# Four graph layers on one core: the first layer's weighted sum one group later, the second layer's mask and maximum in one instruction, and a new order

## What was changed

In layer 0 `apply_rel` of a group moves into the next group, between the two halves of its projections, with a new order on VectorE and ScalarE; ScalarE normalises two groups ahead instead of one. The splits of layer 1's weights, made in one go after group 0, are spread over groups 2 to 4, and the constants that VectorE makes before group 0 are made in group 1. In layer 1 `mask_scores` and `max_scores` become one instruction for each 128 x 128 block of scores, eight (and their readouts) in place of two for each graph. The transposes of a group's first probabilities move from the next group's projections to the end of the group itself, the output projection is done in two parts, and the q and k projections and GpSimd's scaling have a new order. Layers 2 and 3 are as they were; where layer 2 begins, a few calls move with layer 1.

```diff
--- before.py
+++ after.py
@@ -272,33 +272,38 @@
             pe.wait_ge(su_dve, 1)
 
 
-            def l0(g, first):
+            def l0(g, setup=None):
+
+                first = isinstance(g, int) and g == 0
                 pe.wait_ge(hi_ready, g + 1)
                 proj_t(0, m_hi, m_lo, "hi")
+                if not first:
+                    apply_rel(g - 1, 0)
                 pe.wait_ge(lo_ready, g + 1)
                 proj_t(0, m_hi, m_lo, "lo").then_inc(S("g_done"), 1)
-                if first:
-                    pe.wait_ge(su_dve, 2)
-                else:
-                    pe.wait_ge(S("fin0"), g)
-                v0(0)
+                if not first:
+                    turn(g + 1, 5)
+                    apply_rel(g - 1, 1)
+                if setup:
+                    setup()
                 pe.wait_ge(S("gt_ready"), g + 1)
                 for b in range(GB):
                     for c in range(C):
                         m = pe.matmul(ps[:, 4, nodes(b)], h_t[:, c, nodes(b)], buf_a[:, c, nodes(b)],
                                       start=(c == 0), stop=(c == C - 1))
                 m.then_inc(S("rel_done"), 1)
+                if first:
+                    pe.wait_ge(su_dve, 2)
+                else:
+                    pe.wait_ge(S("fin0"), g)
+                v0(0)
+                if first:
+                    turn(1, 5)
                 v0(1)
-                turn(g + 1, 5)
-                pe.wait_ge(S("rel_lo_ready"), g + 1)
-                pe.wait_ge(S("v_lo_ready"), 2 * g + 1)
-                apply_rel(0)
                 pe.wait_ge(S("rel2_ready"), g + 1)
                 for k in range(GB):
                     m = pe.matmul(ps[:, 7, k:k + 1], rel2[:, nodes(k)], ones[:, 0:1], start=True, stop=True)
                 m.then_inc(S("nrm_done"), 1)
-                pe.wait_ge(S("v_lo_ready"), 2 * g + 2)
-                apply_rel(1).then_inc(S("out0_done"), 1)
 
             def v0(half):
 
@@ -306,24 +311,32 @@
                     m = proj_n(half_bank(2, b), (h_hi, h_lo), nodes(b), v0_hi, v0_lo)
                 m.then_inc(S("v_done"), 1)
 
-            def apply_rel(half):
+            def apply_rel(g, half):
+                if half == 0:
+                    pe.wait_ge(S("rel_lo_ready"), g + 1)
+                pe.wait_ge(S("v_lo_ready"), 2 * g + half + 1)
                 for b in (2 * half, 2 * half + 1):
                     cols = slice(b * D, (b + 1) * D)
                     for i, (r, v) in enumerate(((rel_hi, v_hi), (rel_hi, v_lo), (rel_lo, v_hi))):
                         m = pe.matmul(half_bank(2, b), r[:, nodes(b)], v[:, cols], start=(i == 0), stop=(i == 2),
                                       skip_group_check=True)
-                return m
-
...
+            for g in range(3):
+                l0(g)
+            l0(3, turn_adj)
+            with pe.Fori(4, G) as g:
+                l0(g)
 
 
             def project_f(bank, f, w_hi, w_lo, name):
@@ -341,11 +354,16 @@
                     pe.wait_ge(S("masked"), 4 * g)
                 pe.wait_ge(hi_ready, g + G + 1)
                 pe.wait_ge(lo_ready, g + G + 1)
+                project_f(0, 1, q1_hi, q1_lo, "q_done")
                 if isinstance(g, int) and g == 0:
+                    project_f(0, 0, q1_hi, q1_lo, "q_done")
+                    apply_rel(G - 1, 0)
+                    apply_rel(G - 1, 1)
                     pe.wait_ge(S("fin0"), G)
                 for f in range(C):
                     project_f(2, f, k1_hi, k1_lo, "k_done")
-                    project_f(0, f, q1_hi, q1_lo, "q_done")
+                if not (isinstance(g, int) and g == 0):
+                    project_f(0, 0, q1_hi, q1_lo, "q_done")
 
             def scores(g, half):
 
@@ -388,14 +406,14 @@
                                           pr_t[:, C * b2 + f, r, :], start=True, stop=True)
                 m.then_inc(S("pv_done"), 1)
 
-            def project_o(p):
+            def project_o(p, b2, last):
 
                 pe.wait_ge(S("o_lo_ready"), p + 1)
                 if not (isinstance(p, int) and p == 0):
                     pe.wait_ge(S("fin1"), p)
-                for b2 in range(PB):
-                    m = proj_n(half_bank(7, b2), (o_hi, o_lo), nodes(b2), o1_hi, o1_lo)
-                m.then_inc(S("y_done"), 1)
+                m = proj_n(half_bank(7, b2), (o_hi, o_lo), nodes(b2), o1_hi, o1_lo)
+                if last:
+                    m.then_inc(S("y_done"), 1)
 
             def v1(g):
 
@@ -412,21 +430,24 @@
             def l1(g, first_o):
 
                 project_qk(g)
-                pe.wait_ge(S("v1_ready"), g)
-                turn_p(0, 2 * g - 2, 0)
+                turn_p(0, 2 * g - 2, 1)
                 scores(g, 0)
-                turn_p(0, 2 * g - 2, 1)
                 if first_o:
-                    project_o(2 * g - 3)
+                    project_o(2 * g - 3, 1, False)
                 apply_p(0, 2 * g - 2)
                 pe.wait_ge(S("pt_ready"), 8 * g - 4)
                 turn_p(1, 2 * g - 1, 0)
+                if first_o:
+                    project_o(2 * g - 3, 0, True)
                 turn_next(g)
                 turn_p(1, 2 * g - 1, 1)
+                project_o(2 * g - 2, 1, False)
                 scores(g, 1)
                 v1(g)
-                project_o(2 * g - 2)
                 apply_p(1, 2 * g - 1)
+                project_o(2 * g - 2, 0, True)
+                pe.wait_ge(S("v1_ready"), g + 1)
+                turn_p(0, 2 * g, 0)
 
             pe.wait_ge(su_lo, 1)
             project_qk(0)
@@ -434,6 +455,8 @@
             turn_next(0)
             scores(0, 1)
             v1(0)
+            pe.wait_ge(S("v1_ready"), 1)
+            turn_p(0, 0, 0)
             l1(1, False)
             with pe.Fori(2, G) as g:
                 l1(g, True)
@@ -603,21 +628,22 @@
             split(m_hi[:], m_lo[:], ps[:, 0:2, 0:D]).then_inc(su_dve, 1)
             hi_part(0)
             lo_part(0)
+            stats(1, 1, x_in, 32)
             split(v0_hi[:], v0_lo[:], ps[:, 2:4, 0:D]).then_inc(su_dve, 1)
-            stats(1, 1, x_in, 32)
-            dve.wait_ge(w_in2, 16 * len(loads2))
...
@@ -631,21 +657,9 @@
                 dve.tensor_tensor(v_lo[:, cols], ps[:, 2 + half, :], f32(v_hi[:, cols]), ALU.subtract)\
                    .then_inc(S("v_lo_ready"), 1)
 
...
+            def out0(g, between=None):
+
                 v_lo_part(g, 1)
-                hi_part(g + 1)
-                dve.wait_ge(S("nrm_done"), g + 1)
-                dve.tensor_copy(nrm[:], ps[:, 7, 0:GB]).then_inc(S("nrm_ready"), 1)
-                lo_part(g + 1)
                 if between:
                     between()
                 dve.wait_ge(S("out0_done"), g + 1)
@@ -655,11 +669,37 @@
                                                  rnrm[:, b:b + 1], xg(g, b, 1), ALU.mult, ALU.add)
                 i.then_inc(S("fin0"), 1)
 
-            l0(0, (2, x_in, 48), setup_adj)
-            with dve.Fori(1, G - 2) as g:
+            def l0(g, stats_args, between=None):
+                if not (isinstance(g, int) and g == 0):
+                    out0(g - 1, between)
+                dve.wait_ge(S("rel_done"), g + 1)
+                dve.tensor_tensor(rel[:].rearrange("p (b n) -> p b n", b=GB),
+                                  ps[:, 4, :].rearrange("p (b n) -> p b n", b=GB),
+                                  bc(adj_n[:], GB), ALU.mult).then_inc(S("rel_ready"), 1)
+                stats(g + 2, *stats_args)
+                if not (isinstance(g, int) and g == 0):
+                    dve.wait_ge(S("v_done"), 2 * g + 2)
+                    hi_part(g + 1)
+                v_lo_part(g, 0)
+                dve.wait_ge(S("rel_hi_ready"), g + 1)
+                dve.tensor_tensor(rel_lo, rel[:], f32(rel_hi), ALU.subtract).then_inc(S("rel_lo_ready"), 1)
+                if not (isinstance(g, int) and g == 0):
+                    lo_part(g + 1)
+                dve.wait_ge(S("nrm_done"), g + 1)
+                dve.tensor_copy(nrm[:], ps[:, 7, 0:GB]).then_inc(S("nrm_ready"), 1)
+                if isinstance(g, int) and g == 0:
+                    hi_part(1)
+                    lo_part(1)
+
+            l0(0, (2, x_in, 48))
+            l0(1, (3, x_in, 64), setup_vectors)
+            l0(2, (4, x_in, 80))
+            l0(3, (5, x_in, 96), setup_adj)
+            with dve.Fori(4, G - 2) as g:
                 l0(g, (g + 2, x_in, g * 16 + 48))
             l0(G - 2, (0, S("fin0"), 1))
             l0(G - 1, (1, S("fin0"), 2))
+            out0(G - 1)
 
 
             for c in range(C):
@@ -673,19 +713,16 @@
             def mask_scores(g, half, b2):
 
                 p = 2 * g + half
-                dve.wait_ge(S("s_done"), p + 1)
                 if not (isinstance(g, int) and p < 1):
                     dve.wait_ge(S("shifted"), 2 * p + b2 - 1)
-                dve.tensor_tensor(sc[:, b2], ps[:, 0:R, b2 * C * N:(b2 + 1) * C * N].rearrange(
-                    "p r (f n) -> p r f n", f=C),
```

(187 more changed lines are left out.)

## What the kernel has to compute

```python
h = jnp.maximum(_layernorm(x), 0.0)          # ahead of each layer
# layer 0
q, k, v = h @ Wq.T, h @ Wk.T, h @ Wv.T
rel = adj.T[None] * einsum('bnd,bmd->bnm', q, k)
x = x + einsum('bnm,bmd->bnd', rel / norm(rel, axis=2, keepdims=True), v)
# layer 1: 8 heads of 32
s = einsum('bqhd,bkhd->bhqk', h @ Wq + bq, h @ Wk + bk) / sqrt(32) + (1 - adj) * -1e9
x = x + einsum('bhqk,bkhd->bqhd', softmax(s), h @ Wv + bv).reshape(b, n, d) @ Wo + bo
# layer 2: graph attention, leaky_relu(s1 + s2) * adj, softmax, elu(att @ h + beta * h)
# layer 3: (D^-1/2 adj D^-1/2) @ (h @ W) + bias
```

## Where the time went without the edit

| what | before |
|---|---|
| time, median of 3 (lowest to highest) | 811.26 us (809.85 to 811.79) |
| the profiled execution: time; span | 811.56 us; 809.7 us |
| busy over the span: TensorE, VectorE, ScalarE, GpSimd | 720.5, 664.1, 529.2, 502.0 us |
| layer 0, 100 to 150 us: TensorE, VectorE busy | 47.48, 34.41 of 50 us |
| layer 1, 300 to 350 us: TensorE, VectorE, GpSimd busy | 47.51, 46.80, 42.65 of 50 us |
| layer 0 to 1: TensorE busy at 220, 225, 230 us, in 5 us each | 1.36, 5.00, 2.50 us |
| granted TensorE clock in these three | 0.90, 0.50, 0.84 |
| layer 0's score matmuls (L288), 60 to 220 us | 25.3 us in 13 groups |
| layer 0's four adds into xs (L654) from 103.52 us | 1.66 us |

### Profiler output for the unedited kernel

How to read it: one execution, slowest core, us unless ns; L and a number is a source line. 1 busy time by engine, 2 the same in 40 slices (tenths; PEclk the granted TensorE clock), 3 DMA queues, 4 the chain that set the end, 5 groups by cost and what they waited for, 6 DMA issues and landing times.

```text
span 809.7 us, 18967 instructions
## 1 busy us (share of the span) xinstructions
PE 720.5 (89%) x6545; PEld 641.9 (79%) x6545; DVE 664.1 (82%) x1405; ACT 529.2 (65%) x870; POOL 502.0 (62%) x480
## 2 busy tenths in 40 slices
PE   5899999999689999999999999999788888877997
PEld 4888888888577888888888888888677777667997
DVE  4666667676778999999999999999489999969884
ACT  2655545545367777777777777777478888855662
POOL 1633232323178888998888888888445555546982
PEclk9999999999979999999999999999899999999999
DMA  7441000000000000000000000000000000001333
GB/s 226 154 130 51 0 0 0 0 0 0 1 2 1 2 0 0 0 0 0 0 0 0 0 0 0 0 0 0 1 1 0 0 0 0 0 1 53 130 104 130
DMA packets 20915, 19.97 MB, mean 25 GB/s; under 512 B 1696, under 2 KB 20768, under 8 KB 20896
## 3 DMA queue, kind: packets, MB, share of 16 engines
q1 hardware_dynamic: 20896, 19.73, 7.5%
HBM read 11.34 MB, written 8.39 MB: 24 GB/s over the span
## 4 chain that ended last, share of the span: by engine, by line
PE 46%; issue 22%; DVE 17%; ACT 6%; POOL 6%; DMA 1%; SPq 1%; DVEq 0%; POOLq 0%; ACTq 0%
PE ps L242 15%; PE ps L334 12%; PE ps L374 6%; PE ps L363 5%; DVE h_lo L692 4%; DVE st L568 3%; PE ps L524 3%; POOL rstd L1108 2%; PE ps L387 2%; PE ps L466 2%; ACT h_t L883 2%; ACT h_hi L887 2%; DVE xs L794 2%; PE ps L257 2%; DVE xs L800 2%
## 5 line engine op out<-in xcount | busy, mean ns | idle before, releaser
L1152 POOL TENSOR_TENSOR pr<-wstage,mx 128x1024 f32<-128x1024 f32 x64 | 120.8, 1898 | 41.7 <-DVE mx L687 41.7
L1159 POOL TENSOR_TENSOR pr<-pr,rinv 128x1024 f32<-128x1024 f32 x64 | 120.1, 1899 | 7.2 <-DVE rinv L703 7.2
L877 ACT ACTIVATE xn<-xs,nmr,rstd 128x256 f32 (+1 forms) x192 | 99.3, 590 | 7.0 <-POOL nmr L1111 7.0
L679 DVE TENSOR_TENSOR wstage<-ps,maskb 128x1024 f32<-128x1024 f32 x64 | 76.2, 1212 | 21.5 <-PE ps L363 21.5
L568 DVE BATCH_NORM_STATS2 st<-xs 128x6 f32 (+1 forms) x256 | 89.4, 411 | 5.4 <-DMA xs<-in_x_dram 4.4
L1103 POOL TENSOR_TENSOR veps<-mv,eps_c 128x4 f32<-128x4 f32 x64 | 25.5, 399 | 104.7 <-DVE mv L575 104.7
L930 ACT ACTIVATE pr<-pr 128x1024 f32<-128x1024 f32 x64 | 67.7, 1060 | 21.3 <-POOL pr L1152 21.3
L925 ACT ACTIVATE pr_t<-ps 128x512 f32<-128x512 f32 x128 | 69.6, 597 | 16.4 <-PE ps L374 16.4
L687 DVE TENSOR_REDUCE mx<-wstage 128x8 f32<-128x1024 f32 x64 | 76.2, 1211 | 0.5
L696 DVE TENSOR_REDUCE sums<-pr 128x8 f32<-128x1024 f32 x64 | 75.1, 1194 | 0.0
L374 PE MATMUL ps<-ident,pr 128*128 128x128 f32 x512 | 70.0, 280 | 3.5 <-POOL pr L1159 1.9
(11 more groups left out here) (154 smaller groups left out, 2047.9 us busy)
## 6 DMA issues: line engine op xcount, KB each, us to landing
xs<-in_x_dram SPq DMA_DIRECT2D x16, 512.0 KB, 3.5
out_dram<-xs SPq DMA_DIRECT2D x15, 512.0 KB, 2.9
out_dram<-xs SPq DMA_DIRECT2D x2, 256.0 KB, 2.2
wq<-in_L_gnn_Wq_dram SPq DMA_DIRECT2D x1, 256.0 KB, 3.8
wk<-in_L_gnn_Wk_dram SPq DMA_DIRECT2D x1, 256.0 KB, 4.1
wv<-in_L_gnn_Wv_dram SPq DMA_DIRECT2D x1, 256.0 KB, 4.0
w_o<-in_L_gnn_Wo_dram SPq DMA_DIRECT2D x1, 256.0 KB, 5.2
wstage<-in_L_gnn_Wq_dram SPq DMA_DIRECT2D x1, 256.0 KB, 5.4
```

The source lines that it names most:

```text
L679: dve.tensor_tensor(sc[:, b2], ps[:, 0:R, b2 * C * N:(b2 + 1) * C * N].rearrange("p r (f n) -> p r f n", f=C), maskb[:].unsqueeze(1).unsqu ...
L877: i = act.activation(xn[:, b, :], xg(g, b, 1), ACT.Identity, bias=nmr[:, 0, b:b + 1], scale=rstd[:, 0, b:b + 1])
L1152: pool.tensor_tensor(pr[:, half, b2].rearrange("p r f n -> p (r f) n"), sc[:, b2].rearrange("p r f n -> p (r f) n"), bcol(mx[:, b2, :], N) ...
L1159: pool.tensor_tensor(t, t, bcol(rinv[:, 2 * half + b2, :], N), ALU.mult).then_inc(S("prob_ready"), 1)
```

## On the chip

New time over old: 1.0094, so slower.

The changed kernel takes 818.71 us (817.48 to 819.39) against 810.96 us for the kernel before: ratio 1.0094, 95% interval 1.0078 to 1.011. So it is slower, by just under one per cent. The profiled execution took 819.39 us, its span is 817.6 us.

What follows compares the result with a forecast made beforehand. It took nearly full TensorE (47.5 of 50 us) as the bound, only its waits recoverable, provided VectorE did not become the limit. 811 - 7 (layer 0) - 12 (layer 1) - 4 (seams) = 788 us, range 775 to 804.

Steps and rivals of the forecast that it cites:

- Layer 0's groups: Layer 0: TensorE's 0.62 us wait for the add into xs shrinks by some 0.5 us a group, 7 us over 15.
- The seams: Start and passage to layer 1: last weighted sum fills TensorE's idle time, setup no longer delays the first group; 4 us together.
- The price of the fused instruction: Layer 1, VectorE: fused mask and maximum starts every 0.21 us, so eight take 1.7 us against 2.3 for a block.
- gain of 2.2 us a group: Layer 1: VectorE time saved in each group by fusing mask and maximum, about 2.2 us.
- Layer 1's group: Layer 1: moved transpose covers more of the h_hi, h_lo stretch; group falls from 21.9 to 21.1 us, 12 us over 15.
- a floor of 20.8 us a group: Layer 1: TensorE's own work, 47.5/50 of a 21.9 us group, the least a group could take.
- a fixed 2.08 us: Layer 1: duration of h_lo on the group's chain before the next projections, read from the trace before.
- The way to the other side: Layer 1: fused instruction's readout does not overlap, TensorE waits for a transpose; about 1 us a group more, 819 us; slower 0.08.

## Review

### Why the prediction was wrong

The forecast was 788 us, faster; the change measured 818.71 us against 810.96, slower.

- **Layer 0's groups: right.** The prediction took 7 us from TensorE's wait for the add into xs, once a group. That wait of 0.62 us is gone from the trace, and a group went from 11.77 to 11.11 us. With layer 0 and the weight splits changed alone the kernel took 804.2 us against 812.5, 8.3 us less.
- **The seams: wrong.** The prediction took 4 us from the start and from the passage to layer 1. In the changed kernel group 1 of layer 0 starts 2.8 us earlier (28.29 us in place of 31.07), but from layer 0's last group to layer 1's first h_lo (VectorE's low part of the next group's input) it takes 42.9 us in place of 37.2. Together that is 2.9 us lost; with layer 0 changed alone the two cancel. Part of both numbers is a weighted sum that moved from the one stretch into the other; it drops out of their sum.
- **The price of the fused instruction: right.** It was put at 0.21 us for a 128 x 128 block of scores, and it starts every 0.21 us. (The prediction's gain of 2.2 us a group is small for its own rows, which give four times 2.32 less 1.68 us, or 2.6.) VectorE's busy time in layer 1 fell from 46.8 to 41.3 us of 50. But VectorE's total was not what ended last.
- **Layer 1's group: wrong, and this is the step that failed.** The prediction said that the transpose moved behind the output projection covers more of the stretch in which the next group's high and low parts, h_hi and h_lo, are made, so that a group falls from 21.9 to 21.1 us, 12 us in all. The group went to 22.96 us, 16.4 us over 15 groups the other way. The cover itself came: TensorE's wait for h_lo fell from 0.9 to 0.4 us a time. What the sum took as fixed moved: what stands behind ScalarE's copies, TensorE's own time, and the length of h_lo.
- **The main cause is the second part of the output projection, put behind the transposes.** ScalarE's copy o_hi, the high part of the applied probabilities, reuses a buffer that this projection reads, so it waits for it; behind o_hi in ScalarE's queue stand two copies of transposed probabilities, an exponential and the transposed input h_t, and TensorE waits for the first and the last of these, 0.66 us a group. o_hi started 11.57 us into the group. With that part alone put back ahead of the application of the probabilities it started at 10.50 us, TensorE's waits for those copies vanished, the group fell from 22.96 to 22.13 us, and the kernel took 805.1 us in place of 818.7: 13.6 us. The prediction added up TensorE's work and looked at what ended last at the end of the group; it didn't follow what stands behind each copy in ScalarE's queue when a projection moves.
- **TensorE's own time was taken as a floor of 20.8 us a group, and it rose.** Without its waits a group took 20.7 us before, 21.7 in the changed kernel and 21.3 with the part put back. The output projection now stands in pieces: with the values it takes 6.02, 6.91 and 6.47 us a group. The same edit thus gave back 0.44 us of this, so what the 13.6 us owe to the waits and what to the pieces is not parted by a run.
- **The fused instruction made h_lo longer.** The prediction took h_lo as a fixed 2.08 us. It is 1.23 us alone; the rest is GpSimd, which works on SBUF at the same time. Before, GpSimd was idle during part of h_lo, because its next maximum stood behind h_lo. With the fused instruction alone, in the old order, h_lo grew to 2.78 us and the kernel took 821.7 us against 812.5, 9 us more. With the fused instruction and GpSimd's second subtraction held until h_lo was done, h_lo took 1.23 us and the kernel 799.6 us against 811.7, 12 us less. Whether the wait would gain as much with the old two instructions was not run: the 0.82 us by which h_lo is shorter than before make 12.3 us over 15 groups, so nothing shows that the faster instruction gains anything itself. In the changed kernel h_lo is 2.49 us; what that costs there is not shown. The Trainium skill, SBUF — State Buffer, section "SBUF: two separate sides", states that a VectorE instruction with two SBUF inputs and a GpSimd instruction that reads SBUF take a shared pair of ports as an exclusive lock for the whole instruction. The traces agree: beside a subtraction that ends at 325.83, h_lo ended at 326.91, 1.08 us later, near its own 1.23.
- **With the main cause removed, the rest of layer 1's change gains nothing.** With the projection early the kernel took 805.1 us, and with layer 0 changed alone 804.2; a group is 22.13 against 21.89 us. The forecast's 0.8 us a group less does not come even then.
- **The way to the other side had the right time for a wrong reason, by luck.** It gave 819 us, from a readout that would not overlap, and a transpose that waits for its probabilities. Neither happened: the fused instruction starts every 0.21 us, less than its 0.29 us and the readout's 0.08 us together, and the transpose that ends the group waits for vals, the copy of the values, 4.5 us in 12 groups.

What stays open: how much the collision costs within the changed order. Holding both of GpSimd's subtractions back there, with the projection early, made it 813.9 us, although h_lo fell to 1.23 us: the softmax line itself, mask, subtraction, exponential, sum, then stood on the chain.

### What to carry to other kernels

When work moves on one engine, list every copy that waits for it on another engine, and everything that stands behind that copy in the in-order queue; here a move of 0.7 us of matmuls delayed four copies and an exponential by about a microsecond. Work cut into pieces on an engine that is nearly full can take longer by itself: here 6.91 us in place of 6.02. When an instruction becomes faster, ask what it releases earlier and which critical instruction that will run beside: the duration of an instruction with two SBUF inputs such as h_lo, read from a trace, held only for the GpSimd timetable of that trace. A wait that keeps the two apart took 22 us off where the delayed engine had the time to spare (821.7 to 799.6 us), and cost 9 us where it had not (805.1 to 813.9).

### What the runs showed of the hardware that was not expected

- The same subtraction of 128 x 1024 fp32 values, h_lo, took 1.23 us with GpSimd idle, 2.05 with the end of a GpSimd instruction beside it, and 2.78 when a GpSimd instruction of 1.90 us had begun just before. GpSimd loses in its turn: a pair of its subtractions took 4.75 us in the changed kernel, with h_lo beside it, against 3.75 us. Its timeline after:

```profile
317.66 4.75 POOL L1213 TENSOR_TENSOR pr<-wstage,mx 128x1024 f32<-128x1024 f32 x2
...
330.75 3.75 POOL L1213 TENSOR_TENSOR pr<-wstage,mx 128x1024 f32<-128x1024 f32 x2 [0.63 <-DVE mx L723]
```

- The fused add and maximum shows 0.28 us and a readout of 0.08 us, yet one starts every 0.21 us, from PSUM as from SBUF: eight take 1.7 us where the separate add and maximum took 2.3.
